# Position rows written whole, q's axes exchanged in SBUF, value sections joined, operands in two batches

## The chip, the cores and the metric

One core of a Trainium2 chip runs the whole program. The metric is the device time of one execution in microseconds. Of three runs of the kernel before, the median is 785.6 us (784.79 to 786.94).

## The reference

The input is 16 images of 16x16 pixels with 192 channels. Four blocks follow one another, each added to its input: a convolution with gated experts, a quantized feed-forward network, attention with relative positions, and a mixture of one shared and three routed experts. The change touches the attention:

```python
qkv = x.reshape(b, hw, dim) @ qkv_w + qkv_b        # 12 heads of 16 channels, hw = 256
Rh, Rw = rel_pos_h[idx_h], rel_pos_w[idx_w]
r_q = q.reshape(b * nH, h, w, hd)
rel_h = jnp.einsum('bhwc,hkc->bhwk', r_q, Rh)
rel_w = jnp.einsum('bhwc,wkc->bhwk', r_q, Rw)
attn_bias = (rel_h[:, :, :, :, None] + rel_w[:, :, :, None, :]).reshape(b * nH, hw, hw)
attn = jnp.einsum('bqd,bkd->bqk', q, k) * scale + attn_bias
...
```

A softmax over the keys, the product with v and a projection follow.

## The kernel before

The program is written out by hand: each engine has its own list of instructions, in the order of its block in the code, and semaphores tie them together. Nothing is scheduled automatically. The blocks are `sync` (SyncE, SP in the profile, which issues nearly all transfers), `gpsimd` (GpSimd, POOL), `vector` (VectorE, DVE), `scalar` (ScalarE, ACT) and `tensor` (TensorE, PE).

After the convolution and the feed-forward network, `inputs(it)` runs four times, each time for four images (1024 pixels). It has 18 units, each a PSUM bank of 512 columns, in a ring of four banks: for each half of the pixels three units of q and k (each product of five matmuls, since operands are split into a high and a low f16 part) and two units of v, then eight position units. A position unit holds eight image rows or columns; for each it takes three matmuls of 64 columns, whose moving operand is one row (`d == 0`) or one column (`d == 1`) of q from four images, and whose weights (`wrel`) are the position table of that row or column. ScalarE copies the high part of a unit out of PSUM and VectorE then the low part, into `qk` and `rel`. Between them stand the normalisation and transposes of the chunks for the next iteration, and in the last iteration the row maxima of the first images (`first_maximum`).

SyncE writes `qk` and `rel` to the scratch array `qk_rows` in HBM, from where the operands of an image come back in another layout: `qa` holds for each head the rows of q (16 high, 16 high and 16 low), 64 position rows and 12 rows for the maxima, and `ka` the answering rows of k and constants. So one matmul gives scores with positions and with the row maximum taken off. A write of `rel` moves one head's 16 partitions; there are 32 in an iteration. `load_operands` has ten transfers for an image, in a ring of three buffers.

Attention is a `step` for each image. For each of 12 heads TensorE computes a score pair, which ScalarE turns into exponentials (`prob`), and a maximum pair of a later image, which VectorE reduces (`mx`). The table `WHEN` says behind which head the other work stands: `values` (prob times v, three groups of four heads, each in two halves of the keys), `out_tokens`, `out_channels` and `project` (turning, dividing, projecting the image before), and `maxima_rows`, which turns the next image's maxima. ScalarE negates them into `negm`, SyncE's `load_maxima` spreads them into `qa`, and the first score of the next image waits for that. `AHEAD` is by how many heads the maxima run ahead. The experts come last, eight chunks in a loop.

The lines that matter: L1807 position matmuls, L1726 projections, L1112 and L1467 their draining, L411 every transfer of SyncE, L698 the projection bias added on GpSimd, L1752 maxima, L1049 their reduction, L1835 scores, L1847 values.

## Time and profile before

| what | us |
|---|---|
| median of three runs | 785.6 |
| profiled execution | 786.3 |
| its span on the core | 784.5 |
| PE busy | 730.7 |
| DVE busy | 513.5 |
| ACT busy | 454.6 |
| POOL busy | 280.2 |

The span is what the profiler saw on the core, and the execution's own time holds it with what lies around. Busy is the sum of an engine's instructions. The input iterations lie between 146 and 264.5 us of the span, attention up to about 460 us, the experts to the end. A wait shows in the profile as idle time ahead of an instruction, with the one that released it in square brackets.

### The profile page before, as it was taken

The numbers are of one execution on the slowest core, as the hardware profiler recorded it, in microseconds if no ns is written. First come the engines' busy times: TensorE is split into PE (matmuls) and PEld (weight loads), VectorE is DVE, ScalarE is ACT, GpSimd is POOL, SyncE is SP. The second block draws the span as 40 slices with busy tenths as digits, with TensorE's granted clock in tenths as the row PEclk, the third lists the DMA queues.
The fourth block names the chain that finished last, engine by engine and source line by source line (L and its number), as shares of the span: only waits on it lengthen the run. The fifth ranks groups of instructions, "written<-read, shape, count | busy, mean of one in ns | idle before, by whom it ended". The sixth has DMA issues, their size and how long they took to land.

```text
span 784.5 us, 17532 instructions
## 1 busy us (share of the span) xinstructions
PE 730.7 (93%) x6083; PEld 469.8 (60%) x6083; DVE 513.5 (65%) x1286; ACT 454.6 (58%) x812; POOL 280.2 (36%) x388
## 2 busy tenths in 40 slices
PE   7999676899999979999999999999999999999997
PEld 4787354587796745555555545656565656565664
DVE  6889699866548558888888746454545454546453
ACT  6765799656443457676776664444444444444452
POOL 6437256200171235343241013333434343434332
PEclk9898799988779699999999999999999999999999
DMA  8500000066676644444344000000000000000000
GB/s 237 119 2 1 0 1 0 1 178 164 111 206 168 165 114 131 114 120 112 93 123 103 14 1 1 2 22 1 21 1 20 0 20 0 20 0 20 0 21 21
DMA packets 60995, 48.04 MB, mean 61 GB/s; under 512 B 8135, under 2 KB 51975, under 8 KB 60939
## 3 DMA queue, kind: packets, MB, share of 16 engines
q1 hardware_dynamic: 59124, 43.10, 21.7%
q0 software_dynamic: 1824, 4.33, 2.0%
q8 instruction: 27, 0.44, 0.2%
q14 instruction: 20, 0.16, 0.1%
HBM read 28.40 MB, written 17.83 MB: 59 GB/s over the span
## 4 chain that ended last, share of the span: by engine, by line
PE 62%; DVE 15%; ACT 6%; DMA 6%; issue 6%; SPq 4%; POOL 1%; DVEq 1%; ACTq 0%; POOLq 0%
PE S L1933 12%; PE Z L1965 8%; PE S L1807 7%; PE S L1965 5%; PE S L1726 4%; PE Z L1847 4%; DMA qa<-negm 4%; SPq L411 4%; PE T L1752 3%; PE S L1835 3%; DVE xn L1160 2%; PE Z L1726 2%; PE S L1623 2%; PE S L1858 1%; PE Z L1835 1%
## 5 line engine op out<-in xcount | busy, mean ns | idle before, releaser
L766 POOL TENSOR_TENSOR hl<-hf,hh 128x512 f16<-128x512 f32 x96 | 111.0, 1156 | 208.1 <-ACT hh L1537 208.1
L1049 DVE TENSOR_REDUCE mx<-T 128x2 f32<-128x512 f32 x192 | 128.3, 688 | 34.4 <-PE T L1752 33.1
L1537 ACT ACTIVATE hh<-hf 128x512 f16<-128x512 f32 x96 | 60.5, 630 | 81.5 <-DVE hf L1251 81.5
L1933 PE MATMUL S<-wdown,hh 128*128 128x192 f16 x744 | 86.9, 246 | 0.0
L1500 ACT ACTIVATE prob<-S 128x512 f32<-128x512 f32 x128 | 71.2, 590 | 22.8 <-PE S L1835 19.2
L1965 PE MATMUL S<-T,wgu 128*128 128x512 f16 x336 | 79.4, 379 | 0.2
L1965 PE MATMUL Z<-T,wgu 128*128 128x512 f16 x336 | 79.5, 379 | 0.0
L1752 PE MATMUL T<-ka,qa 112*128 112x256 f16 x384 | 76.1, 280 | 2.9 <-DVE mx L1049 1.5
L1251 DVE TENSOR_TENSOR hf<-Z,sg 128x512 f32<-128x512 f32 x48 | 33.0, 687 | 66.1 <-ACT sg L1533 65.8
L1933 PEld LDWEIGHTS S<-wdown,hh 128*128 128x128 f16 x744 | 63.1, 98 | 10.0 <-issue 5.9
L1251 DVE TENSOR_TENSOR hf<-S,sg 128x512 f32<-128x512 f32 x48 | 33.1, 690 | 50.9 <-ACT sg L1533 50.9
L1533 ACT ACTIVATE sg<-Z 128x512 f32<-128x512 f32 x48 | 28.5, 594 | 64.1 <-PE Z L1965 54.8
L1847 PE MATMUL Z<-prob,Vb 128*17 128x256 f32 x768 | 60.4, 387 | 0.4 <-ACT negm L1440 0.4
L1807 PE MATMUL S<-qk,wrel 128*128 128x64 f16 x768 | 58.6, 245 | 0.0
L1807 PEld LDWEIGHTS S<-qk,wrel 128*128 128x128 f16 x768 | 57.2, 110 | 0.4
L1835 PE MATMUL S<-qa,ka 124*128 124x256 f16 x256 | 50.2, 280 | 6.6 <-DMA qa<-negm 6.0
L1965 PEld LDWEIGHTS S<-T,wgu 128*128 128x128 f16 x336 | 32.1, 98 | 38.1 <-DVE hf L1251 3.4
L1965 PEld LDWEIGHTS Z<-T,wgu 128*128 128x128 f16 x336 | 30.8, 97 | 36.2 <-issue 6.4
L1933 PE MATMUL S<-wdown,hl 128*128 128x192 f16 x372 | 51.0, 246 | 0.0
L1242 DVE SCALAR_TENSOR_TENSOR x<-S,comb,x 128x192 f32 (+1 forms) x92 | 34.1, 413 | 22.9 <-PE S L1933 22.7
L1500 ACT ACTIVATE prob<-Z 128x512 f32<-128x512 f32 x64 | 38.1, 595 | 13.1 <-PE Z L1835 11.5
L1752 PEld LDWEIGHTS T<-ka,qa 112*128 112x128 f16 x384 | 36.0, 100 | 14.6 <-DVE mx L1049 6.4
(284 smaller groups left out, 1420.9 us busy)
## 6 DMA issues: line engine op xcount, KB each, us to landing
qk_rows<-rel SPq DMA_DIRECT2D x128, 64.0 KB, 2.0
qk_rows<-qk SPq DMA_DIRECT2D x12, 512.0 KB, 4.8
qa<-qk_rows SPq DMA_DIRECT2D x32, 128.0 KB, 3.0
qa<-qk_rows SPq DMA_DIRECT2D x16, 256.0 KB, 3.6
x<-in_x SPq DMA_DIRECT2D x8, 384.0 KB, 5.4
out<-x SPq DMA_DIRECT2D x7, 384.0 KB, 2.6
qa<-qk_rows SPq DMA_DIRECT2D x32, 64.0 KB, 2.6
ka<-qk_rows SPq DMA_DIRECT2D x32, 64.0 KB, 2.9
```

The costliest lines, as they stand in the source:

```text
L766: gp.tensor_tensor(hl[:, e % 2, m, :], hf[:, m, :], hh[:, e % 2, m, :], ALU.subtract).then_inc(h_lo, 1)
L1049: dve.tensor_reduce(mx[:, o, :, h], m_ring[h % 2].rearrange("p (t k) -> p t k", t=2), AX.X, ALU.max).then_inc(m_drained, 1)
L1251: dve.tensor_tensor(hf[:, m, :], g_ring[j % 2][1], sg[:, j % 2, :], ALU.mult).then_inc(g_drained, 1)
L1500: act.activation(prob[:, i, :], s_ring[i % 3], ACT.Exp, scale=HD ** -0.5).then_inc(s_drained, 1)
L1537: act.activation(hh[:, e % 2, m, :], hf[:, m, :], ACT.Copy).then_inc(h_hi, 1)
L1726: last = pe.matmul(dst, lhsT, rhs, start=(n == 0), stop=(n == len(parts) - 1))
L1752: last = pe.matmul(m_ring[h % 2][:, qt * PX:(qt + 1) * PX], qa[0:QROWS, o, h, qt * P:(qt + 1) * P], ka[0:QROWS, o, h, :], start=True, stop ...
L1807: last = pe.matmul(blk, wrel[:, w, d, r, :], qv[k], start=(n == 0), stop=(n == 2))
L1835: last = pe.matmul(s_ring[h % 3][:, kt * PX:(kt + 1) * PX], ka[0:SROWS, o, h, kt * P:(kt + 1) * P], qa[0:SROWS, o, h, :], start=True, stop ...
L1847: last = pe.matmul(z_bank[h % 4 * 2 * HD:h % 4 * 2 * HD + HD + 1, 0:PX], Vb[:, o, kt, h, :], prob[:, h, kt * PX:(kt + 1) * PX], start=(kt ...
L1933: last = pe.matmul(d_bank[half][:, t * C:(t + 1) * C], h[:, e % 2, m, tok], wdown[:, w, e, m, :], start=(k == m == 0), stop=(k == 2 and m ...
L1965: last = pe.matmul(g_ring[j % 2][k], wgu[:, w, cols], t[:, u, :], start=(fresh and i == 0), stop=(not fresh and i == 3))
```

## The change

A copy of q is made on GpSimd with the two pixel axes exchanged (`turned`), and the column positions read that copy; a wait for it stands ahead of them. A write of `rel` takes a whole tile of up to 128 partitions, with the four kinds of rows of a head and channel beside one another in HBM; `ka`'s constants are loaded in the same order. The ten loads of an image are two batches of five with a semaphore each: the first (query heads 0 to 7, key heads 0 to 3) is issued for the image three ahead once eight heads have been scored, the second for the image two ahead. `AHEAD` goes from 4 to 5, and in `WHEN` the two halves of a value group stand behind one head. The division of an image's output is one pair of VectorE instructions instead of two. GpSimd's bias additions stand behind the copies of each iteration. The weights of the projection are cast earlier, some semaphores are merged, and the values of an image are copied ahead of the pieces of the experts' weights.

```diff
-QK_OUT, REL_OUT = 16 * QK, 16 * 2 * TH
+QK_OUT, REL_OUT = 16 * QK, 16 * 2
+REL_KINDS = 4
...
-AHEAD = HEADS // 3
-
-
-
-WHEN = {"values2": (1, 2), "out_tokens": (4, 5), "values0": (5, 6), "out_channels": 7, "out_low": 9, "maxima_rows": 8,
-        "project": (11, 11), "values1": (10, 11)}
+AHEAD = 5
+BATCHES = ((0, TH, 0, TH // 2), (TH, HEADS, TH // 2, HEADS))
+BATCH = 16 * 5
+
+
+
+WHEN = {"values2": (1, 1), "out_tokens": (3, 4), "values0": (5, 5), "out_channels": 7, "out_low": 8, "maxima_rows": 7,
+        "project": (11, 11), "values1": (9, 9)}
 MOE_AT = 5
...
         where["late"] = where["inputs"]
+        turned = over("inputs", "turned", [P, 2, 2, QN], F16)
...
             sp.wait_ge(f_res, FFN_DONE)
             for i in range(RING):
-                load(ka[KROWS:SROWS, i, :, :], a["k_rows"], k_const)
-
...
-            def write_inputs(it, last=False):
-
-                def write(m, src, done):
-
-                    dst = qk_rows[m, 0:2 * HD, :, bass.ds(it * QN, QN)]
-                    load(dst.rearrange("(k c) h x -> (c h) k x", k=2), src, done)
+                load(ka[KROWS:QROWS, i, :, :], a["k_rows"][0:REL_KINDS * HD, :, :].rearrange("(k c) h x -> c k (h x)", c=HD), k_const)
+                load(ka[QROWS:SROWS, i, :, :], a["k_rows"][REL_KINDS * HD:, :, :], k_const)
...
+            rows = qk_rows.rearrange("m r h x -> (m r h) x")
+            rel_base = QK * 2 * P
...
+            def write_heads(it):
 
                 sp.wait_ge(i_drained, it * UNITS + QK_UNITS + QK)
                 for m in range(QK):
-                    write(m, qk[:, :, m, :], qk_out)
-                if last:
+                    dst = head_rows(m)[:, :, bass.ds(it * QN, QN)]
+                    load(dst.rearrange("(k c) h x -> (c h) k x", k=2), qk[:, :, m, :], qk_out)
+
+            def write_rel(it, d):
+
+                sp.wait_ge(i_drained, it * UNITS + REL_UNIT + 4 * d + 4)
+                for m in range(2):
+                    count = min(HEADS - m * TH, TH) * HD
+                    first = rel_base + m * P * REL_KINDS
+                    dst = rows[first:first + count * REL_KINDS, :].rearrange("(p k) x -> p k x", k=REL_KINDS)
+                    load(dst[:, 2 * d:2 * d + 2, bass.ds(it * QN, QN)], rel[0:count, d, :, m, :], rel_out[d])
+
+            def load_operands(b, o, batch):
+
+                q0, q1, k0, k1 = BATCHES[batch]
+                landed, px = operands[batch][o], bass.ds(b * PX, PX)
+
+                def heads(buf, row, kinds, begin, end, first):
+
+                    m, at = (first + begin) // TH, (first + begin) % TH
+                    load(buf[row * HD:(row + kinds) * HD, o, begin:end, :], head_rows(m)[0:kinds * HD, at:at + end - begin, px], landed)
+
+                heads(qa, 0, 1, q0, q1, 0)
+                heads(qa, 1, 2, q0, q1, 0)
+                heads(ka, 0, 2, k0, k1, HEADS)
+                heads(ka, 2, 1, k0, k1, HEADS)
+                q = REL_KINDS * HD
+                load(qa[KROWS:QROWS, o, q0:q1, :],
+                     rows[rel_base + q0 * q:rel_base + q1 * q, px].rearrange("(h q) x -> q h x", q=q), landed)
+
...
+            for it in range(B // QB):
+                write_heads(it)
+                if it == B // QB - 2:
+                    load_operands(0, 0, 0)
+                    load_operands(0, 0, 1)
+                if it == B // QB - 1:
                     sp.wait_ge(z_drained, 1)
                     load_maxima(0, 0)
                 for d in range(2):
-                    sp.wait_ge(i_drained, it * UNITS + REL_UNIT + 4 * d + 4)
-                    for m in range(2):
-                        for h in range(TH):
-                            load(rel_rows(m)[h, 2 * d:2 * d + 2, :, bass.ds(it * QN, QN)].rearrange("k c x -> c k x"),
-                                 rel[h * HD:(h + 1) * HD, d, :, m, :], rel_out[d])
-
-            def load_operands(b, o):
-
-                def heads(buf, row, kinds, first):
...
-            for it in range(RING - 1):
-                write_inputs(it)
-
-            for b in range(RING - 1):
-                load_operands(b, b)
-
-            for it in range(RING - 1, B // QB):
-                write_inputs(it, it == B // QB - 1)
-                if it == RING - 1:
-                    load_operands(RING - 1, RING - 1)
-
-            def step(b, o, ahead):
-                if ahead > 1 and not (isinstance(b, int) and b == 0):
+                    write_rel(it, d)
+                    if it == B // QB - 2:
+                        load_operands(1 + d, 1 + d, 0)
+                        load_operands(1 + d, 1 + d, 1)
+
+            def step(b, o):
+                if not (isinstance(b, int) and (b == 0 or b + 2 >= B)):
                     sp.wait_ge(s_filled, b * HEADS)
-                    load_operands(b + 2, (o + 2) % RING)
-                if ahead:
+                    load_operands(b + 2, (o + 2) % RING, 1)
+                if not (isinstance(b, int) and b + 1 >= B):
                     sp.wait_ge(z_drained, 4 * b + 3)
                     load_maxima(b + 1, (o + 1) % RING)
-
-            step(0, 0, 2)
-
-            sp.wait_ge(qk_out, QK_OUT * (B // QB))
-            for d in range(2):
-                sp.wait_ge(rel_out[d], REL_OUT * (B // QB))
+                if isinstance(b, int) and b == 0:
+                    sp.wait_ge(qk_out, QK_OUT * (B // QB))
+                    for d in range(2):
+                        sp.wait_ge(rel_out[d], REL_OUT * (B // QB))
+                if not (isinstance(b, int) and b + 3 >= B):
+                    sp.wait_ge(s_filled, b * HEADS + TH)
+                    load_operands(b + 3, o, 0)
+
+            step(0, 0)
             with sp.Fori(0, STEADY // RING, 1) as it:
                 for j in range(RING):
-                    step(it * RING + j + 1, (j + 1) % RING, 2)
+                    step(it * RING + j + 1, (j + 1) % RING)
             for b in range(STEADY + 1, B):
-                step(b, b % RING, min(B - 1 - b, 2))
+                step(b, b % RING)
...
-            for n in range(CHUNKS - 2, CHUNKS):
-                next_norm(n, 0)
...
-            add_proj_b(0)
-            with gp.Fori(1, CHUNKS, 1) as n:
-                add_proj_b(n)
+            def turn_queries(it, u):
+
+                if it:
+                    gp.wait_ge(i_filled, it * UNITS)
+                gp.wait_ge(i_drained, it * UNITS + QK_UNITS * u + 2)
+                for m in range(2):
+                    for k in range(2):
+                        images = slice(u * CN, (u + 1) * CN)
+                        last = gp.tensor_copy(turned[:, k, m, images].rearrange("p (b w h) -> p b w h", w=IMG, h=IMG),
+                                              qk[:, k, m, images].rearrange("p (b h w) -> p b w h", w=IMG, h=IMG))
+                last.then_inc(q_turned, 1)
 
             gp.wait_ge(w_hi, 2)
             gp.tensor_tensor(wproj[:, 1:4:2, :], projs[:, :, :], wproj[:, 0:4:2, :], ALU.subtract).then_inc(w_lo, 1)
+            add_proj_b(0)
+            add_proj_b(1)
+            for it in range(B // QB):
+                if 0 < it < B // QB - 1:
+                    next_norm(it + CHUNKS - 3, 0)
+                turn_queries(it, 0)
+                turn_queries(it, 1)
+                if it:
+                    add_proj_b(2 * it)
+                    add_proj_b(2 * it + 1)
+
...
 
-            def norm(b, qt):
-
-                dve.wait_ge(t_filled[qt], 2 * b + 1)
-                o = t_bank[qt][:, 0:3 * P].rearrange("p (h d) -> p h d", d=2 * HD)
-                dve.reciprocal(oinv[:, qt, :], o[:, :, HD]).then_inc(o_inv, 1)
-                dve.wait_ge(o_inv, 2 * b + qt + 1)
-                dve.tensor_tensor(on[:, qt, :, :], o[:, :, 0:HD], oinv[:, qt, :].unsqueeze(2).broadcast_to([P, HEADS, HD]),
-                                  ALU.mult).then_inc(t_drained[qt], 1)
+            def norm(b):
+
+                for qt in range(2):
+                    dve.wait_ge(t_filled[qt], 2 * b + 1)
+                o = S[0][:, :].rearrange("p (t x) -> p t x", t=2)[:, :, 0:3 * P].rearrange("p t (h d) -> p t h d", d=2 * HD)
+                dve.reciprocal(oinv[:, :, :], o[:, :, :, HD]).then_inc(o_inv, 1)
+                dve.wait_ge(o_inv, b + 1)
+                dve.tensor_tensor(on[:, :, :, :], o[:, :, :, 0:HD], oinv[:, :, :].unsqueeze(3).broadcast_to([P, 2, HEADS, HD]),
+                                  ALU.mult).then_inc(t_drained[0], 1)
...
                             act.activation(warm[:, 0:1], negone[:, 0:1], ACT.Exp)
-
-                            act.activation(wproj[:, 0:4:2, :], projs[:, :, :], ACT.Copy).then_inc(w_hi, 1)
...
 
             ffn_step(CHUNKS - 1, 1, False)
             act.wait_ge(late_in, LATE)
+            act.activation(wproj[:, 0:4:2, :], projs[:, :, :], ACT.Copy).then_inc(w_hi, 1)
...
 
-                if h == 0:
-                    pe.wait_ge(operands[o], (third + 1) * (16 * 10))
+                for batch, (_, _, first, _) in enumerate(BATCHES):
+                    if h == first:
+                        pe.wait_ge(operands[batch][o], (third + 1) * BATCH)
...
                     ps = take_input(it, j)
+                    if j == REL_UNIT + 4:
+                        pe.wait_ge(q_turned, 2 * it + 2)
                     for i in range(IMG // 2):
                         r = half * IMG // 2 + i
-                        qv = [qk[:, k, m, :].rearrange("p (b h w) -> p b h w", b=QB, h=IMG) for k in range(2)]
-                        qv = [q[:, :, r, :] if d == 0 else q[:, :, :, r] for q in qv]
+                        q = turned if d else qk
+                        qv = [q[:, k, m, :].rearrange("p (b y x) -> p b y x", b=QB, y=IMG)[:, :, r, :] for k in range(2)]
...
                 if not (isinstance(b, int) and b == 0):
-                    pe.wait_ge(t_drained[qt], (3 - qt) * b)
+                    pe.wait_ge(t_drained[qt], (3 - 2 * qt) * b)
```

In TensorE's list the column positions of an iteration of the loop read, before (`S` is the PSUM tile, `ident` and `xn` the transposes of a chunk):

```order
L1807 MATMUL S<-qk,wrel 128x64 [waits in_drained]
L1807 MATMUL S<-qk,wrel 128x64 x23
L1715 MATMUL Z<-ident,xn 128x128 [waits n_norm,f_yscaled,n_low]
L1715 MATMUL Z<-ident,xn 128x128 x3
L1717 MATMUL Z<-ident,xn 64x128 x4
```

and now, two units of row positions later:

```order
L1837 MATMUL S<-qk,wrel 128x64 [waits in_drained]
L1837 MATMUL S<-qk,wrel 128x64 x23
L1837 MATMUL S<-turned,wrel 128x64 [waits q_turned,in_drained]
L1837 MATMUL S<-turned,wrel 128x64 x23
L1837 MATMUL S<-turned,wrel 128x64 [waits in_drained]
L1837 MATMUL S<-turned,wrel 128x64 x23
```

The number and the places of the matmuls are as before; the last four units read `turned`, and the first of these waits for GpSimd.

SyncE's list around the third and fourth iteration, before (76 partitions of constants and the operand loads stand elsewhere; `qa<-negm` are the maxima of image 0 and 1):

```order
L411 DMA qk_rows<-qk 128x2x1024 [waits in_drained]
L411 DMA qk_rows<-qk 128x2x1024 x2
L411 DMA qa<-negm 12x12x256 [waits z_drained]
L411 DMA qk_rows<-rel 16x2x1024 [waits in_drained]
L411 DMA qk_rows<-rel 16x2x1024 x15
L411 DMA qk_rows<-rel 16x2x1024 [waits in_drained]
L411 DMA qk_rows<-rel 16x2x1024 x15
L411 DMA qa<-negm 12x12x256 [waits z_drained]
```

and now, from the last position rows of the third iteration on:

```order
L416 DMA qk_rows<-rel 128x2x1024 [waits in_drained]
L416 DMA qk_rows<-rel 64x2x1024
L416 DMA qa<-qk_rows 16x8x256
...
L416 DMA qk_rows<-qk 128x2x1024 [waits in_drained]
L416 DMA qk_rows<-qk 128x2x1024 x2
L416 DMA qa<-negm 12x12x256 [waits z_drained]
L416 DMA qk_rows<-rel 128x2x1024 [waits in_drained]
L416 DMA qk_rows<-rel 64x2x1024
L416 DMA qk_rows<-rel 128x2x1024 [waits in_drained]
L416 DMA qk_rows<-rel 64x2x1024
L416 DMA qa<-negm 12x12x256 [waits z_drained]
```

The 32 writes of 16 partitions are four, and the loads of images 0, 1 and 2 all stand between q's writes of the third iteration and those of the fourth, where before image 0 and 1 came ahead of the third and image 2 ahead of the fourth.

TensorE's list in attention around the first value group of an image (`Z<-prob,Vb`), before:

```order
L1847 MATMUL Z<-prob,Vb 17x256 [waits z_drained,score_drained,values_copied]
L1847 MATMUL Z<-prob,Vb 17x256 x3
L1835 MATMUL S<-qa,ka 128x256 [waits score_drained]
L1835 MATMUL S<-qa,ka 128x256
L1752 MATMUL T<-ka,qa 128x256 [waits max_drained]
L1752 MATMUL T<-ka,qa 128x256
L1847 MATMUL Z<-prob,Vb 17x256 x4
```

and now:

```order
L1877 MATMUL Z<-prob,Vb 17x256 [waits z_drained,score_drained,values_copied]
L1877 MATMUL Z<-prob,Vb 17x256 x7
L1865 MATMUL S<-qa,ka 128x256 [waits score_drained]
L1865 MATMUL S<-qa,ka 128x256
L1780 MATMUL T<-ka,qa 128x256 [waits max_drained]
L1780 MATMUL T<-ka,qa 128x256
```

The score and the maximum that stood between the halves now stand behind both.

## Rows read from the trace of the kernel before

**Rows 1.** Busy time by stretch: from:to, length, each engine, clock, DMA share, GB/s.
```profile
177.10:204.90 27.80, 27.63 (x280) 22.40 (x279) 16.12 (x36) 14.20 (x26) 1.90 (x6) 0.81 0.67 151
...
232.50:264.50 32.00, 30.37 (x297) 23.83 (x295) 21.48 (x39) 10.94 (x18) 2.87 (x7) 0.82 0.71 171
264.50:293.00 28.50, 24.21 (x203) 13.51 (x201) 18.51 (x32) 16.47 (x33) 10.86 (x18) 0.85 0.52 130
293.00:457.00 164.00, 159.46 (x1597) 92.55 (x1594) 133.23 (x265) 115.51 (x245) 51.02 (x97) 1.00 0.38 97
457.00:784.50 327.50, 312.49 (x2400) 187.14 (x2397) 164.41 (x476) 155.54 (x250) 118.89 (x110) 1.00 0.03 10
```

**Rows 2.** Groups by line, DVE: count, then busy us, mean ns, idle before.
```profile
L1049 DVE TENSOR_REDUCE mx<-T 128x2 f32<-128x512 f32 x192 | 128.3, 688 | 34.4 <-PE T L1752 33.1
L1112 DVE TENSOR_TENSOR rel<-S,rel 128x512 f16<-128x512 f32 x32 | 22.1, 690 | 34.0 <-ACT rel L1467 33.9
```

**Rows 3.** Timeline of PE, first and second input iteration: start, length, instruction, count.
```profile
162.13 1.56 PE L1807 MATMUL S<-qk,wrel 128*128 128x64 f16 x48
163.53 0.64 PE L1715 MATMUL Z<-ident,xn 128*128 128x128 f32 x4
...
164.44 12.87 PE L1807 MATMUL S<-qk,wrel 128*128 128x64 f16 x144
177.12 5.19 PE L1726 MATMUL S<-T,wqkv 128*128 128x512 f16 x15
...
184.69 3.40 PE L1726 MATMUL S<-T,wqkv 128*128 128x512 f16 x15
```

**Rows 4.** Busy time by stretch: feed-forward, then the first position stage.
```profile
112.00:116.00 4.00, 2.88 (x21) 1.35 (x19) 3.86 (x8) 3.98 (x6) 2.40 (x4) 1.00 0.00 0
...
168.00:170.00 2.00, 2.00 (x19) 2.00 (x18) 0.74 (x2) 0.60 (x1) 0.00 (x0) 1.00 0.73 186
...
172.00:174.00 2.00, 2.00 (x20) 2.00 (x18) 0.69 (x1) 0.28 (x1) 0.00 (x0) 0.50 0.80 142
```

**Rows 5.** Timeline of DVE, a low part between the position units.
```profile
167.55 0.68 DVE L1061 TENSOR_TENSOR T<-Z,T 128x512 f16<-128x512 f32 x1
```

**Rows 6.** Groups by line, POOL.
```profile
L698 POOL TENSOR_TENSOR x<-x,proj_b 128x768 f32 (+1 forms) x8 | 14.5, 1811 | 0.0
...
L715 POOL COPY Vb<-V 128x408 f32<-128x408 f32 x16 | 8.2, 515 | 0.0
...
L689 POOL MEMSET V<- 128x384 f32 x1 | 0.8, 778 | 5.2 <-DVE hq L963 5.2
```

**Rows 7.** Timeline of POOL, the last instruction of a norm step.
```profile
186.36 0.20 POOL L683 TENSOR_TENSOR ln_shift<-ln_tmp,negone 128x4 f32<-128x4 f32 x1
```

**Rows 8.** Timeline of PE, last position stage, first scores of images 0, 1, 2.
```profile
247.87 0.86 PE L1807 MATMUL S<-qk,wrel 128*128 128x64 f16 x24
...
264.65 0.61 PE L1835 MATMUL S<-qa,ka 124*128 124x256 f16 x2
...
279.68 0.57 PE L1835 MATMUL S<-qa,ka 124*128 124x256 f16 x2 [3.93 <-DMA qa<-negm]
...
293.25 0.39 PE L1835 MATMUL S<-qa,ka 124*128 124x256 f16 x2 [0.19 <-DMA qa<-negm]
```

**Rows 9.** Timeline of SyncE's queue: issues of the last writes and of loads.
```profile
257.69 17.56 SPq L411 DMA_DIRECT2D qk_rows<-rel  x32
...
277.43 4.47 SPq L411 DMA_DIRECT2D qa<-qk_rows  x6
```

**Rows 10.** Timeline of PE, a half value group, and the two halves joined.
```profile
403.61 0.63 PE L1847 MATMUL Z<-prob,Vb 128*17 128x256 f32 x8
...
463.02 1.06 PE L1847 MATMUL Z<-prob,Vb 128*17 128x256 f32 x16
```

**Rows 11.** Chain of waits, in order of time: start, length, what; two neighbouring steps.
```profile
411.54 2.95 DMA qa<-negm
423.52 2.99 DMA qa<-negm
```

More of the change, by code:

```diff
@@ L455, in _ @@
             load(projs[REST:P, 1, :], a["proj_w"][P:C, :], late_in)
-            load(stage[:, 0, :], a["qkv"][0:P, :], stage_in[0])
-            load(stage[0:REST, 1, :], a["qkv"][P:C, :], stage_in[1])
-            load(stage[REST:P, 1, :], a["qkv"][P:C, :], stage_in[1])
+            load(stage[:, 0, :], a["qkv"][0:P, :], qkv_in)
+            load(stage[0:REST, 1, :], a["qkv"][P:C, :], qkv_in)
+            load(stage[REST:P, 1, :], a["qkv"][P:C, :], qkv_in)
             sp.wait_ge(f_res, FFN_DONE)
@@ L1170, in step @@
                         maximum(b + 2, (o + 2) % RING, i - HEADS + AHEAD)
-                    if tail and i in WHEN["out_tokens"]:
-                        norm(b - 1, WHEN["out_tokens"].index(i))
+                    if tail and i == WHEN["out_tokens"][1]:
+                        norm(b - 1)
                     if tail and i == WHEN["out_low"]:
```

65 lines of the change are left out of this document (26 added, 39 removed).

## The prediction

> **What bounds the kernel now.** I read the busy time by stage first. [rows 1] has one row for the second of four input iterations, one for the last, one for the first two attention steps, one for the rest of attention and one for the experts. TensorE is busy for 27.63 of 27.80 us in the second iteration and 159.46 of 164 us in steady attention, so its own queue of matmuls is what I cut up next. The experts (327.5 us) hold no line of the diff apart from the end of image 15, and I leave them as they are. The executions add up so: span 784.5 us, 786.3 us for the profiled execution, 785.6 us for the median of the runs. I sum against 786.3 and take 0.7 off at the end.
>
> Inside an input iteration the position stage stands out. [rows 3] shows it for the first iteration: 48 matmuls of 64 columns pass in 1.40 us (162.13 to 163.53), eight transposes in 0.91 us, and then 144 matmuls of the same shape take 12.68 us (164.44 to 177.12). The first 48 of these are again row positions (q's image rows, contiguous), at 1.40/48 = 29 ns each. The other 96 are the column positions, which read q with a step of 16 elements, and they are left with 11.28 us: 118 ns each, four times as long for the same 64 columns. The granted clock is not the reason: it reads 1.00 at 168 to 170 us with the slow matmuls already running, and 0.50 at 172 to 174 us with as many of them [rows 4]. So the clock falls to the 1.2 GHz level while the slow matmuls run, and what follows pays: 15 projection matmuls take 5.19 us right behind the stage and 3.40 us later [rows 3].
>
> **The change part by part.**
>
> *Exchanged q.* The 96 column matmuls now read a copy of q whose inner axis is contiguous. On TensorE alone the stage becomes 192 x 29 ns + 0.91 = 6.5 us. But VectorE must drain its eight units at 690 ns [rows 2] and do two low parts of 0.68 us [rows 5]: 6.9 us. I take 7.0 us where 15.0 us stood (162.13 to 177.12): -8.0 us. Over the whole iteration VectorE has 16.12 us of work and TensorE 27.63 - 11.3 + 2.8 - 1.8 = 17.3 us, so an iteration of 27.8 - 8.0 - 1.8 = 18.0 us is not below either. Three iterations: -24.0 us.
>
> In the last iteration maxima of the first images stand between the units, and the stage runs from 247.87 to 264.65 [rows 8], 16.8 us. Afterwards VectorE bounds it: eight times 690 + 688 ns [rows 2] is 11.0 us, so -5.8 us.
>
> *Clock.* The 1.8 us of [rows 3] go in the second and third iteration; in the fourth the projections wait for maxima in between, and I count half: -4.5 us together. This needs the clock to stay up while TensorE waits for VectorE. In the feed-forward part TensorE was busy for only 2.88 of 4 us and the clock read 1.00 [rows 4], so I expect it to.
>
> *What makes the copy.* GpSimd gets eight copies of 128x512 per iteration, four for each half, and the column matmuls wait for all. No row shows GpSimd reading with a step of 32 bytes. From below: a contiguous copy of 408 elements took 515 ns [rows 6], so 512 take 0.65 us. In between: a memset that writes single elements 17 apart took 778 ns for 384 [rows 6], 1.04 us for 512. From above: TensorE's ratio of four for the same step gives 2.6 us. In the second and third iteration the copies stand behind a norm step of GpSimd that ended at 186.56 us [rows 7], 9.4 us after the iteration's start at 177.12; without the slow clock that is 7.6 us. The column matmuls would start 27.8 - 15.0 - 1.8 = 11.0 us in, plus 1.40 + 0.91 + 1.40 us for the row positions and transposes: 14.7 us. So 7.1 us are free, 0.89 us a copy. I take the memset's rate, the row nearest in kind: 8 x 1.04 = 8.3 us, a wait of 1.2 us in each of two iterations: +2.4 us. At 0.65 us a copy the wait is nothing; at 2.6 us it is 13.7 us each. In the first and fourth iteration no norm step stands ahead, the copies start after the first two units, and these iterations are longer: I estimate 13 us free. Behind the copies queue two additions of the projection bias, 1.81 us each [rows 6]; VectorE waits for the last pair before attention, and it is done while the last four units still drain.
>
> The rows above hold no GpSimd read of this kind, only its bounds. The Trainium skill (GPSIMD Engine Reference, Performance pitfalls for Q7 kernels) says that a read of SBUF whose inner step is over 8 bytes takes about 2.9 cycles an element instead of about 1.9. At the 1.2 GHz of that page this is an estimate of 1.24 us a copy, 9.9 us for eight, a wait of 2.8 us in place of 1.2 us in each of two iterations, and a sum 3.2 us longer. It speaks against the change by that much, and no run here shows it yet.
>
> *Position rows.* 32 writes of 16 partitions per iteration become four. Before, SyncE needed 17.56 us to issue the 32 of the last iteration [rows 9], and the maxima of image 1 were queued behind them: TensorE idled 3.93 us before 279.68 [rows 8]. Afterwards four issues cost about 2.2 us. The first two attention steps ran from 264.65 to 293.25 [rows 8], 28.6 us, part of it at the low clock (mean 0.85 in [rows 1]). Afterwards step 0 needs VectorE for 12 x 0.69 = 8.3 us, and the maxima of image 1, done after seven heads (4.8 us), need their transposes, the negation and a transfer of 2.95 us [rows 11], some 9 us; I take 10.0, and 11.4 for step 1. What is late next: 30 operand loads now stand in SyncE's queue between q's writes of the third and of the fourth iteration. At 4.47/6 = 0.75 us each [rows 9] they take 22.4 us, against about 21 us between the two moments at which these writes could start, and with the four position writes q's last write and the first maxima come up to 3.6 us late. The first scores have some of that to spare; +1.5 us. Together 28.6 - 22.9 = -5.7 us.
>
> *Attention step.* A step took 11.98 us (411.54 to 423.52, [rows 11]). Joining the two halves of a value group saves the break between them: eight matmuls took 0.63 us and sixteen joined ones, which the kernel has once, 1.06 us [rows 10], so 0.20 us for each of three groups, 0.6 us a step. The maxima come one head earlier, which ends a wait of 0.19 us for their transfer [rows 8]. Against that, VectorE has to keep up: 133.23 us of 164 [rows 1], 81%, or 9.7 us of a step, and with values in longer blocks the score and maximum pairs between them run closer together than VectorE drains. Bounds are 0 and 0.85 us; I take 0.65 us over 13 steady steps: -8.5 us. Two-batch loads issue the same ten transfers per image, earlier for the first batch; the joined division takes one pair of VectorE instructions instead of two. Both lie beside TensorE's work: 0, and if the second batch landed late, TensorE would wait at the fifth maximum, some 11 us after the batch's issue.
>
> *Rest.* The merged semaphores and the earlier cast of the projection weights are behind other waits: 0, at most 0.5 us.
>
> Sum: -24.0 - 5.8 - 4.5 + 2.4 - 5.7 - 8.5 = -46.1. 786.3 - 46.1 = 740.2, less 0.7 for the median: 739.5, so 740 us.
>
> **The rivals.**
>
> GpSimd becomes the bound. For: strided reads cost TensorE a factor of four [rows 3], and eight copies stand in a row. Against: the strided memset cost less than twice the contiguous rate. From 1.5 to 2.8 us a copy the waits in the four iterations grow to 2 x (8c - 7.1) + 2 x (8c - 13) (the second term from 1.6 us on): 10 to 49 us, in place of 2.4. That is 747 to 787 us; 2.6 us gives 781.
>
> The other side: the same copies, above 2.8 us each, eat everything. At 3.5 us the waits are 72 us and the time 809 us. No row of [rows 6] comes near 7 ns an element, so I give it little.
>
> The clock stays at 1.2 GHz in the input part, because TensorE now waits for VectorE in the stage. 30 projection matmuls at (5.19 - 3.40)/15 cost 3.6 us an iteration, the 40 value products of 192 columns in proportion 1.8 us: three iterations +16 us, 756 us. For: it fell in the same stage before [rows 4]. Against: the feed-forward row with gaps and clock 1.00 [rows 4].
>
> Attention gains nothing, because VectorE or SyncE's queue takes over the released time: 740 + 8.5 + 2, 750 us.
>
> The copy does not help because the limit is 64 columns under a fresh weight load, not the step. Then the time is 786 us; the row positions, at 29 ns with weights of the same shape, speak against it.
>
> **How the numbers follow.** My forecast (730 to 748) 0.62; GpSimd bound between 1.5 and 2.8 us 0.14; attention without gain 0.11; the low clock 0.08; GpSimd above 2.8 us 0.03; no help 0.02. The lower end is the sum without waits: no copy wait (-2.4), TensorE's 6.5 us in the stages (-1.5), 0.85 us a step (-2.6), no late start and a shorter first step (-2.5): 731. The upper end takes in 1.6 us a copy (+9), attention without gain (+10.5) and a late start of 3.6 us in all: 762. Range 730 to 764. A measurement of this kernel tells 0.3%, about 2.4 us, from no change. Faster 0.95, within 0.3% 0.02, slower 0.03.
>
> **What would show it.** In the profile after: the column matmuls at about 29 ns each and an input iteration of 18 to 19 us with VectorE's drains back to back in the stage; the clock at 1.00 from one iteration to the next; GpSimd copies of 0.65 to 1.25 us and a wait of TensorE for them of 0 to 3 us; no idle of some 4 us at the start of attention; steps of 11.2 to 11.5 us. Column matmuls still near 118 ns, copies above 1.5 us or steps of 12 us would each make the prediction wrong in its place.

## The result and the profile after

The changed kernel takes 740.3 us (median of four runs, 739.8 to 746.9); the kernel before takes 786.3 us beside it. The ratio is 0.943, 95% interval 0.937 to 0.949. The forecast was 740. The stages of the profiled execution (740.1 us) answer [rows 1]; columns as there, the last three being granted clock, DMA share and GB/s:

```profile
core 0: us, PE busy (x) PEld busy (x) DVE busy (x) ACT busy (x) POOL busy (x), PEclk, DMA share, GB/s
145.38:171.14 25.76, 22.35 (x315) 17.17 (x316) 20.72 (x34) 14.51 (x28) 14.72 (x14) 0.93 0.45 129
171.14:190.40 19.26, 17.63 (x285) 13.62 (x281) 14.51 (x34) 14.07 (x26) 13.31 (x18) 1.00 0.52 182
209.45:235.58 26.13, 21.29 (x305) 15.47 (x302) 23.72 (x44) 11.22 (x19) 16.51 (x21) 0.98 0.77 236
235.58:259.17 23.59, 21.96 (x201) 13.77 (x201) 17.62 (x29) 15.93 (x33) 5.70 (x11) 0.88 0.49 136
259.17:414.60 155.43, 151.89 (x1625) 101.08 (x1626) 129.97 (x239) 115.44 (x252) 54.94 (x103) 1.00 0.39 104
414.60:738.30 323.70, 309.21 (x2366) 185.61 (x2364) 162.05 (x470) 151.91 (x242) 118.90 (x110) 1.00 0.03 10
```

The second iteration takes 19.26 us at a clock of 1.00. The clock is low in the first two attention steps (0.88). By stage, in us, with the prediction's terms added up for the same stretches (its 1.5 us of late start counted ahead of the first score):

| stretch | before | after | difference | predicted |
|---|---|---|---|---|
| four input iterations, to the first score | 118.7 | 90.2 | -28.5 | -30.4 |
| attention steps 0 and 1 | 28.6 | 23.6 | -5.0 | -7.2 |
| steps 2 to 15 | 167.5 | 155.4 | -12.1 | -8.5 |
| experts | 323.7 | 323.7 | 0.0 | 0.0 |

With 0.6 us ahead of the iterations this makes the 46.2 us between the spans. The forecast total was met because its errors cancel: the input part and the first two steps gave 4.1 us less than forecast, steps 2 to 15 gave 3.6 us more. That the sum came out within 0.3 us is luck.

TensorE's rows in the first and third iteration, where [rows 3] showed 96 column matmuls in 11.28 us:

```profile
162.10 1.56 PE L1837 MATMUL S<-qk,wrel 128*128 128x64 f16 x48
...
165.81 2.47 PE L1837 MATMUL S<-turned,wrel 128*128 128x64 f16 x79
170.65 0.66 PE L1837 MATMUL S<-turned,wrel 128*128 128x64 f16 x17 [2.37 <-issue]
...
206.65 2.96 PE L1837 MATMUL S<-turned,wrel 128*128 128x64 f16 x96 [1.37 <-POOL turned L718]
```

The column matmuls now pass at 2.8 us for 96 (206.65 to the next matmul at 209.45), 29 ns each, like the row positions. Two idles are new: 1.37 us for GpSimd's copies (1.46 in the second iteration), and 2.37 us in the first iteration between two matmuls of one unit, where the program has no wait. At the start of attention:

```profile
235.58 0.58 PE L1865 MATMUL S<-qa,ka 124*128 124x256 f16 x2 [3.24 <-DMA qa<-negm]
235.96 0.63 PE L1780 MATMUL T<-ka,qa 112*128 112x256 f16 x2
```

The idle of 3.93 us of [rows 8] before step 1 has shrunk to 0.66 us, but 3.24 us stand before step 0, and the pairs of matmuls behind it start 0.43 us apart instead of the 0.22 us they take at a granted clock of 1.00. SyncE's queue shows why (start, duration):

```profile
227.21 0.60 SPq L416 DMA_DIRECT2D qa<-qk_rows  x1
227.85 2.12 SPq L416 DMA_DIRECT2D qk_rows<-qk  x3
230.02 1.41 SPq L416 DMA_DIRECT2D qa<-negm  x1
```

q's last write and the first maxima went out directly behind the last of the thirty operand loads, and the maxima's transfer took 5.42 us in the chain of waits, against 2.95 in [rows 11]. In steady attention, the first projection row of two images twelve steps apart:

```profile
269.44 0.99 PE L1904 MATMUL S<-wproj,o 128*128 128x192 f16 x10
...
403.19 0.99 PE L1904 MATMUL S<-wproj,o 128*128 128x192 f16 x10
```

That is 11.15 us a step; the same two rows of before stand at 303.91 and 448.29, 12.03 us a step.

### The profile page after: what moved, and what is told of

It is laid out like the page before. It is cut to its first block, busy times and chain, and to the rows that moved or that the text cites. A ratio compares the mean times of both kernels' runs of the same rounds, so it can differ in the third digit from the quotient of the medians.

```text
span 738.3 us, 17428 instructions
## 1 busy us (share of the span) xinstructions
PE 679.0 (92%) x6083; PEld 441.2 (60%) x6083; DVE 507.4 (69%) x1254; ACT 450.3 (61%) x812; POOL 314.7 (43%) x420
## 4 chain that ended last, share of the span: by engine, by line
PE 57%; DVE 19%; ACT 7%; issue 7%; DMA 5%; POOL 3%; SPq 1%; DVEq 1%; ACTq 0%; POOLq 0%
PE S L1962 12%; PE Z L1994 8%; PE S L1994 6%; PE Z L1877 4%; PE T L1780 4%; DMA qa<-negm 3%; PE S L1865 3%; PE S L1753 2%; DVE xn L1189 2%; DVE mx L1077 2%; POOL turned L718 2%; PE Z L1753 2%; PE S L1650 2%; PE Z L1865 1%; PE S L1888 1%
## 5 line engine op out<-in xcount | busy, mean ns | idle before, releaser
L1077 DVE TENSOR_REDUCE mx<-T 128x2 f32<-128x512 f32 x192 | 125.2, 689 | 23.8 <-PE T L1780 23.2
L1560 ACT ACTIVATE sg<-Z 128x512 f32<-128x512 f32 x48 | 28.5, 594 | 64.1 <-PE Z L1994 54.8
L1994 PEld LDWEIGHTS S<-T,wgu 128*128 128x128 f16 x336 | 32.1, 98 | 38.1 <-DVE hf L1280 3.4
L1877 PE MATMUL Z<-prob,Vb 128*17 128x256 f32 x768 | 51.1, 384 | 0.3 <-ACT negm L1468 0.2
L1688 PE MATMUL S<-xqT,wq 96*128 96x512 bf16 x96 | 27.5, 412 | 14.6 <-ACT xqT L1413 8.2
L742 POOL TENSOR_TENSOR carry_g<-negone 128x1 f32<-128x1 f32 x16 | 3.0, 185 | 83.8 <-PE Z L1877 83.6
```

Source lines behind the costliest of these rows:

```text
L1077: dve.tensor_reduce(mx[:, o, :, h], m_ring[h % 2].rearrange("p (t k) -> p t k", t=2), AX.X, ALU.max).then_inc(m_drained, 1)
L1877: last = pe.matmul(z_bank[h % 4 * 2 * HD:h % 4 * 2 * HD + HD + 1, 0:PX], Vb[:, o, kt, h, :], prob[:, h, kt * PX:(kt + 1) * PX], start=(kt ...
L1994: last = pe.matmul(g_ring[j % 2][k], wgu[:, w, cols], t[:, u, :], start=(fresh and i == 0), stop=(not fresh and i == 3))
```

## The experiments

All are the changed kernel with the edit shown. Iterations, the stretch from the first score to the experts and the mean step (over the same twelve steps) are read from TensorE's timeline of each profiled execution, since most single idles are smaller than the intervals of the ratios. The text and the table count iterations from 1, the code (`it`) and its comments from 0.

| kernel | median us | ratio to before, interval | iterations 1, 2, 3, 4 | attention | step |
|---|---|---|---|---|---|
| before | 786.3 | | 31.1, 27.8, 27.6, 32.2 | 196.1 | 12.03 |
| changed | 740.3 | 0.937 to 0.949 | 25.8, 19.3, 19.1, 26.1 | 179.0 | 11.15 |
| e1_strided | 772.9 | 0.979 to 0.990 | 31.7, 29.0, 29.7, 31.9 | 178.5 | |
| e2_loads_late | 741.0 | 0.940 to 0.948 | 25.1, 19.2, 19.1, 23.6 | 183.0 | |
| e9_loads_early | 737.5 | 0.935 to 0.943 | 25.5, 19.1, 19.1, 24.0 | 177.0 | |
| e3_turn_first | 739.8 | 0.938 to 0.946 | 25.9, 17.8, 18.4, 26.7 | 179.3 | |
| e4_const_late | 739.2 | 0.937 to 0.946 | 23.5, 19.5, 19.1, 26.4 | 178.2 | |
| e7_pieces | 749.0 | 0.946 to 0.955 | 25.7, 19.2, 19.1, 34.8 | 179.4 | |
| e5_old_table | 752.5 | 0.952 to 0.961 | 25.8, 19.1, 19.1, 26.2 | 191.4 | 12.00 |
| e10_split | 751.2 | 0.949 to 0.957 | 26.1, 20.2, 19.1, 25.7 | 185.7 | 11.71 |
| e6_old_joined | 755.3 | 0.956 to 0.964 | 24.7, 20.8, 19.1, 26.1 | 194.8 | 12.22 |
| e8_all | 742.4 | 0.940 to 0.947 | 23.5, 18.1, 19.5, 31.8 | 178.1 | |
| e8b_all | 738.1 | 0.933 to 0.941 | 22.6, 19.7, 20.4, 24.1 | 177.6 | |
| e12_spread | 733.1 | 0.931 to 0.934 | 23.5, 18.1, 18.4, 24.1 | 177.6 | |

**The exchanged axes alone.**

```diff
-q = turned if d else qk      # column positions read the copy
+qv = [q[:, :, :, r] if d else q[:, :, r, :] for q in qv]   # of qk, step 16
```

> The changed kernel with one edit: the column-position matmuls read q itself again, with a step of 16 elements; GpSimd still makes the copies and the matmuls still wait for them. Theory A (the step of the read is what cost the time, and it also drew the clock down): 96 column matmuls near 118 ns each, granted clock of the second and third input iteration about 0.82 instead of 1.00, these iterations 27 to 28 us instead of 19.1, first and fourth 5 to 6 us longer; 740.3 + 5.3 + 8.5 + 8.6 + 5.9 = 768.6, so 764 to 774 us. Rival B (the stage became short because SyncE issues 4 position writes instead of 32 and nothing waits behind them; the step of the read matters little): column matmuls near 29 ns and 738 to 744 us.

```profile
178.25:207.21 28.96, 27.42 (x280) 22.38 (x279) 16.12 (x36) 14.19 (x26) 14.24 (x18) 0.79 0.33 110
...
195.93 11.46 PE L1837 MATMUL S<-qk,wrel 128*128 128x64 f16 x96 [1.37 <-POOL turned L718]
```

The windows and the timeline of this kernel: 96 matmuls from 195.93 to 207.21, 118 ns each, and a clock of 0.79. It came out at 772.9 us, 32.6 us slower; the four iterations are 32.1 us longer. Theory A holds, though the second and third iteration took 29.0 and 29.7 us where it had 27 to 28; the waits for the copies (1.37 and 1.26 us) still stand in them. The fourfold time and the lower clock both belong to the step of the read.

**SyncE's queue at the start of attention.** First image 2's loads behind the first maxima, then all thirty loads an iteration earlier:

```diff
 # e2_loads_late
                 load_maxima(0, 0)
+                load_operands(2, 2, ...)      # both batches; no longer in iteration 2
 # e9_loads_early
-                if it == B // QB - 2:         # loads of images 0, 1, 2
+                if it == 1:                   # image 0's ahead of write_heads(1)
```

> The changed kernel with the ten operand loads of image 2 issued behind the first maxima's transfer instead of ahead of q's last write. Theory A (the order of SyncE's queue makes the first scores late): q's last write is issued when its units are drained, near 222.3 us instead of 227.85; the maxima's transfer starts near 229 and takes 3 to 3.5 us instead of 5.42; TensorE's wait of 3.24 us before the first score falls under 1 us and the pairs of scores and maxima behind it take 0.22 us instead of 0.43: 735 to 738 us. Rival B (the negation and the transfer itself set the start; the loads then only collide with them at another place): a wait of 2 to 3 us stays, 739.5 to 741 us. Rival C (image 2's operands or the position writes behind them now come late in steps 0 and 1): new waits of TensorE in the first two steps, 741 to 745 us.

> The changed kernel with the thirty operand loads of images 0, 1 and 2 one input iteration earlier: image 0's ahead of the second iteration's write of q (behind a wait for the first iteration's writes), the others behind it. The run with image 2's loads behind the first maxima took TensorE's wait before the first score from 3.24 to 0.88 us, and then the fourth iteration's position writes, queued behind these loads, held up the seventh exponential for 4.97 us. Theory A (both came from the order of SyncE's queue alone): with the loads out of the fourth iteration's way q's last write is issued near its units' end, the wait before the first score is under 1 us, no exponential waits for position writes, the first pairs of scores and maxima take 0.22 us: 740.3 - 2.4 - 2.5, 734.5 to 737 us. Rival B (what is saved in front comes back as waits for the maxima's transfers in steps 0 and 1): 738 to 741 us. Rival C (the loads collide with the writes of the second and third iteration, and GpSimd's or ScalarE's wait for them holds TensorE): new waits in these iterations, 741 us or more.

```profile
241.24 1.08 ACT L1529 ACTIVATE prob<-S 128x512 f32<-128x512 f32 x2 [4.97 <-DMA qk_rows<-rel]
```

In e2 (its ScalarE row above) the wait before the first score fell to 0.88 us and the pairs behind it took 0.22 us. But the position writes now stood behind the ten loads; the exponentials from head 6 on overwrite `rel`, so ScalarE waited 4.97 us and TensorE 3.92. The gain was given back: rival C, by the position writes. In e9 (below, TensorE) the wait is 1.31 us, no exponential waits, and the four iterations and attention together are 4.4 us shorter than the changed kernel's:

```profile
233.07 0.38 PE L1868 MATMUL S<-qa,ka 124*128 124x256 f16 x2 [1.31 <-DMA qa<-negm]
233.29 0.38 PE L1783 MATMUL T<-ka,qa 112*128 112x256 f16 x2
```

The order of the queue made most of the late start. The wait stayed above the "under 1 us" of theory A, the median of 737.5 lies just above its 737, and the interval overlaps the changed kernel's.

**GpSimd's copies first.**

```diff
-                    next_norm(it + CHUNKS - 3, 0)
                 turn_queries(it, 0)
+                    next_norm(it + CHUNKS - 3, 0)
```

> The changed kernel with GpSimd's copies of the first half of an iteration ahead of its norm step instead of behind it. Theory A (the copies are late because the norm step stands ahead of them): TensorE's waits of 1.46 and 1.37 us for the copies vanish, 737 to 738 us. Rival B (VectorE's drains of the stage are as late as the copies, so the wait only changes its name): 739.5 to 741 us. Rival C (the norm step, now later, delays the normalisation and the transposes of the last images): a new wait of TensorE of 1 to 3 us in the third iteration, 740 to 743 us.

No wait for the copies is left; the second and third iteration are 1.5 and 0.7 us shorter, with waits of 0.18 to 0.19 us for VectorE's drains behind them. In the fourth, TensorE then waited 1.25 us for image 0's operands, which no rival had: SyncE's queue had not become faster. From the first iteration to the experts the profiled execution is 1.2 us shorter (its whole span 2.5 us, the rest lies ahead of the iterations); the median fell by 0.5 us, within the interval, to a time that rival B had named. Theory A holds for the wait, not for the whole saving.

**The idle inside a unit.**

```diff
-            for i in range(RING):   # six loads of constant rows, after the feed-forward part
+                if it == 1:         # the same loads, ahead of write_heads(1)
```

> The changed kernel with the six loads of constant rows issued at the start of the second iteration instead of in the first. In the first iteration TensorE stands still for 2.37 us in the middle of a unit, where the program has no wait, while the DMA engines are over 95% busy and one instruction packet is under way. Theory A (its instructions come late, behind that traffic): with some 1.4 MB less to move the idle falls to 0 to 1 us, 737.5 to 739 us. Rival B (the idle belongs to the place in the program and not to the traffic): it stays at 2.4 us at the same matmul, 740 us. Rival C (the idle goes to the second iteration with the loads): 740 us, with an idle of the same kind there.

```profile
166.74 3.14 PE L1838 MATMUL S<-turned,wrel 128*128 128x64 f16 x96
```

In this kernel the 96 column matmuls run through, and the first iteration is 2.3 us shorter. In the changed kernel the DMA view shows the engines' busy tenths for 166 to 172 us in 40 slices, and for 168.0 to 168.5 us, where the idle began, one instruction packet (packets, MB, share of 16 engines):

```profile
DMA  9969888999999999999998999999999999998786
...
q8 instruction: 1, 0.02, 12.9%
```

The idle went with the traffic, as theory A has it; the time, 739.2 us, lies just above its range, and the interval overlaps the changed kernel's. That TensorE was out of instructions is supported by when the packet comes. In the changed kernel it begins at 168.29 us and takes 1.03 us, and TensorE goes on at 170.65, 2.36 us after its begin. Eight of these kernels have the idle in the first iteration, 1.72 to 2.47 us long; in all eight TensorE goes on 2.28 to 2.48 us after that packet's begin. In e4 the packet takes 0.92 us, hardly less, but begins 0.24 us behind the first column matmul, where the changed kernel has 2.48 us. So the packet is late rather than slow; why it begins late among the data is not shown.

**Position rows in pieces.**

```diff
-load(dst[:, 2 * d:2 * d + 2, ...], rel[0:count, d, :, m, :], rel_out[d])
+for h in range(0, count, HD):
+    load(dst[h:h + HD, 2 * d:2 * d + 2, ...], rel[h:h + HD, d, :, m, :], rel_out[d])
```

> The changed kernel with the position rows written in pieces of 16 partitions, 24 per iteration instead of 4, all else kept. Theory A (SyncE's issue time stands on the path to attention): at 0.55 us each, 20 more issues are 11 us an iteration; in the third iteration the thirty operand loads stand in the same queue, so q's last write and the first maxima start some 11 us later, and part of it comes back where the exponentials wait for the last position writes: 749 to 760 us. Rival B (SyncE has that much to spare, and the whole-tile writes were worth little): 740 to 744 us.

```profile
221.43 5.75 SPq L416 DMA_DIRECT2D qk_rows<-rel  x12
...
233.64 2.10 SPq L416 DMA_DIRECT2D qk_rows<-qk  x3
...
242.59 0.59 PE L1866 MATMUL S<-qa,ka 124*128 124x256 f16 x2 [9.62 <-DMA qa<-negm]
```

8.7 us slower, 749.0 at the lower edge of theory A. Twelve pieces take 5.75 us of SyncE; q's last write goes out at 233.64 instead of 227.85, 5.8 us later where theory A had some 11, and the first score waits 9.62 us instead of 3.24.

**The order of attention.** The old table whole, the new one with split groups, and joined groups at the old places:

```diff
-AHEAD = 5
-WHEN = {"values2": (1, 1), "out_tokens": (3, 4), "values0": (5, 5), "out_low": 8, "maxima_rows": 7, "values1": (9, 9), ...}
 # e5_old_table: AHEAD = 4
+WHEN = {"values2": (1, 2), "out_tokens": (4, 5), "values0": (5, 6), "out_low": 9, "maxima_rows": 8, "values1": (10, 11), ...}
 # e10_split: AHEAD = 5
+WHEN = {"values2": (1, 2), "out_tokens": (4, 5), "values0": (5, 6), "out_low": 9, "maxima_rows": 7, "values1": (9, 10), ...}
 # e6_old_joined: AHEAD = 4
+WHEN = {"values2": (2, 2), "out_tokens": (4, 5), "values0": (6, 6), "out_low": 9, "maxima_rows": 8, "values1": (11, 11), ...}
```

> The changed kernel with the order of attention's work as in the kernel before: each value group in two halves one head apart, maxima four heads ahead instead of five, transposes of maxima behind head 8. Operand loads stay in two batches. Theory A (the joined groups and the places of that table carry the shorter step): a step of 11.9 to 12.0 us instead of 11.4 us, 746 to 750 us. Rival B (the step is shorter because of the loads in two batches or the joined division): 740 to 742 us.

> The changed kernel with value groups in two halves one head apart again, while maxima stay five heads ahead and their transposes behind head 7, as in the changed kernel; the output's transposes and low parts stand one head later, where the old table has them. The old table whole made steps of 12.07 us, against 11.4. Theory A (the break between two halves is what costs, 0.20 us for each of three groups): steps of 11.9 to 12.1 us, 746 to 750 us. Rival B (the earlier maxima carry it, because the wait for their transfer goes): steps of 11.3 to 11.6 us, 739 to 742 us. Both in part: 743 to 746 us.

> The changed kernel with joined value groups, but each at the later of its two old places, with maxima four heads ahead and their transposes behind head 8, as before. Theory A (joining is what saves, the places are indifferent): 740 to 742 us. Rival B (the earlier maxima are needed as well, since less time is left behind them for the negation and the transfer of 3.5 us): waits of TensorE for the maxima of 0.4 to 0.9 us a step, 744 to 750 us. Rival C (joining saves nothing and the places do it all): a step of 11.9 us or more, 746 to 750 us, without such waits.

The old table makes steps of 12.00 us, nearly the 12.03 of the kernel before: the table, with `AHEAD`, carries the shorter step, and the loads in two batches and the joined division add almost nothing. (The 12.07 and 11.4 us in the expectations are not means over these twelve steps.) e5's 752.5 us lies above theory A's 746 to 750. With the groups split, but maxima early, the steps are 11.71 us. So of the 0.85 us between the two tables, 0.56 go with the joins and with the output's transposes and low parts, which e10 also has one head later, and 0.29 with the other places and the earlier maxima. The 0.56 are not all breaks between halves: in the twelve steps TensorE also waits 2.58 us for the maxima's transfer in e10 and 0.95 us in the changed kernel, 0.14 us a step. No run changes the joins alone. e10's time, 751.2, is above the range of theory A although its step is below it; its profiled execution (748.8) also lost 0.9 us in the second iteration and waited 1.61 us for maxima in step 2. e6 was to isolate the join and did not: behind head 11 the projection's halves stand between those of the third group, which stayed split, and nothing stands ahead of the projection any more:

```profile
322.82 0.59 PE L1904 MATMUL S<-wproj,o 128*128 128x192 f16 x5 [0.37 <-DVE o L1166]
```

Eleven of the twelve steps wait here 0.37 us for VectorE's low part, and at 12.22 us a step is longer than with split groups. None of its three theories has that mechanism, and 755.3 us lies outside all their ranges; the run suggests that a joined group pays only where it leaves the other waits covered.

**All three idles together.**

```diff
 # e8_all:     e3 + e9, and the constant rows at the start of iteration 2 (ahead of write_heads(2))
 # e8b_all:    e3 + e9 + e4 (constant rows at the start of iteration 1)
 # e12_spread: e3 + e4, and
+if it == 2: load_operands(0, 0, ...)          # ahead of write_heads(2)
 write_heads(it)
+if it == 2: load_operands(1, 1, ...)
 write_rel(it, 0)
+if it == 2: load_operands(2, 2, ...)          # ahead of write_rel(2, 1)
```

> The changed kernel with three edits together: operand loads of the first images one iteration earlier, the copies of the first half ahead of GpSimd's norm step, the constant rows loaded at the start of the third iteration instead of in the first. Theory A (three separate idles: 2.4 us in the middle of the first iteration's position stage, 1.46 and 1.37 us for the copies, 3.24 us and the low clock at the start of attention): the savings add up, 740.3 - 2.3 - 2.8 - 4.9, 729 to 733 us. Rival B (SyncE's queue paces the fourth iteration, so that what is saved ahead of it is waited for there, as when the copies came first): 735 to 739 us.

> The changed kernel with the same three edits together, but the constant rows are loaded at the start of the second iteration, ahead of image 0's operands. With the constant rows behind twenty operand loads they came 4.78 us late for the fourth iteration's first maximum, and the fourth iteration began 61.2 us after the first (the changed kernel: 64.1). Theory A (the three idles are separate, and only the place of the constant rows took the saving): the constants' wait goes, 740.3 - 2.3 - 2.8 - 4.4, 730 to 733 us. Rival B (SyncE's queue paces the fourth iteration whatever the order): a wait for operands or constants of 2 us or more stays there, 735 to 739 us.

> The changed kernel with the constant rows at the start of the second iteration, the copies of the first half ahead of GpSimd's norm step, and the operand loads of images 0, 1 and 2 one place earlier each: image 0's ahead of the third iteration's write of q, image 1's behind it, image 2's between that iteration's position writes. With all of these loads crowded into the second iteration, an idle of 1.36 us inside a unit came back there and ScalarE stood 3.46 us for q's write to land in the third. Theory A (the loads must only not meet the writes at full DMA load): none of these idles appears, the wait before the first score is about 1.3 us and the first pairs take 0.22 us; 740.3 - 2.3 - 2.8 - 4.4, 730 to 734 us. Rival B (the third iteration is now the crowded one and waits for q's write or for operands there): 735 to 738 us.

In e8 the constant rows, behind twenty loads, came too late, and 742.4 us lies outside both ranges; in e8b the second iteration was too full. TensorE's row of e8 and one of e8b:

```profile
213.28 0.61 PE L1784 MATMUL T<-ka,qa 112*128 112x256 f16 x2 [4.78 <-DMA ka<-in_k_rows]
```

```profile
187.49 1.68 PE L1841 MATMUL S<-turned,wrel 128*128 128x64 f16 x49 [1.36 <-issue]
```

The idle inside a unit was back, one iteration later, and in the third ScalarE waited 3.46 us for q's write to land before overwriting q. So e8b met its rival's time, but not by the rival's wait. Spread out, e12 shows none of these, in the windows of its second iteration and its first two steps:

```profile
169.46:187.58 18.12, 17.75 (x281) 13.52 (x279) 15.74 (x37) 13.85 (x26) 13.48 (x18) 1.00 0.87 254
...
230.04:252.00 21.96, 19.85 (x200) 12.28 (x201) 17.75 (x30) 15.72 (x33) 6.87 (x12) 1.00 0.55 154
```

733.1 us, ratio 0.933 (0.931 to 0.934), an interval wholly below the changed kernel's: it beats both. The savings add up to 7.2 us of the 9.5 expected by theory A, whose range it meets.

## Why the prediction came out, point by point

*Exchanged q.* The stage was to take 7.0 us; without the wait for the copies it took 6.75 (182.19 to 190.40, less 1.46). Iterations two and three fell by 8.5 us each, where 8.6 was the sum of stage, clock and copies. This step held, and e1 shows it to be the change's main part.

*The first iteration* was to fall by 8.0 us and fell by 5.4. Of the missing 2.6 us, 2.0 lie in the stage, which took 9.0 us (162.10 to 171.14) instead of 7.0, and 0.6 in a wait ahead of it (1.04 us for VectorE's part of q and k, 0.46 before), whose cause is open. The step that failed is that nothing but VectorE's drains would bound the stage: TensorE also stood 2.37 us where its next instruction packet was late while the DMA engines were full (e4).

*GpSimd.* Eight copies took 8.51 us together:

```profile
178.87 8.51 POOL L718 COPY turned<-qk 128x512 f16<-128x512 f16 x8
```

1.06 us each (the estimate from the strided memset was 1.04; the mean of one is shown as 1.14), and TensorE waited 1.46 and 1.37 us where 1.2 was forecast. By the Trainium skill (GPSIMD Engine Reference, Performance pitfalls for Q7 kernels) a read whose inner step is over 8 bytes takes about 2.9 cycles an element instead of about 1.9, an estimate of 1.24 us each. The trace agrees in direction, at 2.1 to 2.2 ns an element against 1.3 for the contiguous copy of 408 in 516 ns, and the estimate was 9 to 16% too long here.

*Last iteration.* The stage was taken to be bounded by VectorE at 11.0 us and took 9.2 (223.16 to 232.34): VectorE's drains and maxima start 0.60 us apart there, though each is shown 0.70 us long, and the last of them end behind the stage, at 234.10. The 1.5 us for the late start was the other mis-sized term: 3.24 us. Stage and wait together took 12.4 us where 12.5 stood, which is luck. The queue of thirty loads had been named as what is late next, but its sum was short. The loads took 22.1 us of SyncE, near the forecast 22.4; the 1.8 us for the third iteration's own writes of q were left out, and q's last write went out 5.5 us late (227.85 instead of about 222.3), not up to 3.6. The low clock behind the wait was in no step: steps 0 and 1 took 23.6 us where 21.4 stood, and 21.96 in e12, at a clock of 1.00.

*Position rows.* The step held in kind: in pieces they cost 8.7 us (e7), by way of the first maxima.

*Attention step.* 0.65 us a step were taken of the bounds 0 to 0.85, and 0.88 came, above the upper one (0.05 of it because I read one step of before, 11.98, where the mean of twelve is 12.03). Steps 2 to 15 are also fourteen, where thirteen were counted. The join was priced at 0.6; e10 is 0.56 slower, with the output's work moved too. The mis-sized term is the earlier maxima, left with 0.05 us, where e5 and e10 show 0.29 together with the moved places. That gain is not the wait that the prediction named: TensorE waits as long for the maxima's transfer in e5 (2.54 us in twelve steps) as in e10 (2.58). Where it comes from stays open. VectorE kept up (129.97 of 155.43 us).

*Rivals.* None came: copies over 1.5 us, a low clock through the input part, an attention without gain and a limit other than the step are each contradicted by a row above. A low clock stayed in the first two attention steps (0.88, before 0.85).

## What to carry to other kernels

A matmul operand read with a long step can be worth a copy on an engine with spare time: four times the matmul's time here, and the clock besides. When a stage is shortened, look at what it hid: here the transfers then filled the DMA engines, and the maxima (5.42 us instead of 2.95) and an instruction packet came late; spread loads over the queue by when they are needed, ahead of a write that somebody waits for. Price a late start with its upper bound if the queue is already full on paper.

## What was not expected of the hardware

TensorE stood for 1.4 to 2.5 us between two matmuls of one unit while the DMA engines were nearly full; 1.4 MB less traffic removed it (e4), and it came back where the traffic went (e8b). In the first iteration TensorE went on 2.28 to 2.48 us after an instruction packet's begin in all eight kernels that have this idle.

VectorE's drains and maxima of 128x512 are shown 0.70 us long, but start 0.60 us apart when they follow one another (223 to 234 us of the changed kernel), so lengths added up gave 11.0 us for a stage of 9.2.

The granted clock in the 5.9 us that follow TensorE's idle at the start of attention was 0.51 after 3.24 us (changed kernel), 0.71 after 3.27 (e4) and after 2.54 us (e3), and 1.00 after 2.70 (e10), 1.31 (e9) and 1.29 us (e12).

```profile
235.58:241.50 5.92, 5.92 (x32) 3.66 (x36) 4.07 (x6) 3.58 (x6) 0.17 (x1) 0.51 0.78 244
```

```profile
230.04:236.00 5.96, 5.42 (x48) 2.98 (x48) 4.89 (x9) 4.63 (x9) 1.34 (x2) 1.00 0.85 264
```

These are windows behind the first score of the changed kernel and of e12: the 1.2 GHz level for nearly the whole of the first, 2.4 GHz in the second. After idles of 2.2 to 2.4 us in the first iteration the next 15 projections took 3.40 us in the changed kernel and 5.09 in e6. So idles of the same length have different outcomes, and what decides between them stays open.
